# Gated attention and FFN on eight cores: a later start for GpSimd's weight sums, attention tiles rectified in one run, an earlier flag read

## The edit

Four edits of order, none of the arithmetic. GpSimd waits for all 16 normalised tiles before its first weight sum. ScalarE rectifies the four tiles of the second unit one after another and copies product 1 away afterwards. TensorE turns the tokens two products earlier in the half stage, and VectorE's order follows (half hidden tiles 2 and 3 come later among the turned sums). TensorE reads the mask flag into a register after the second of four query products, and branches on it after the fourth.

```diff
-    TURN_Z3_AFTER = ("p", 2, 2, 1)
+    TURN_Z3_AFTER = ("p", 1, 3, 1)
...
             pool.wait_ge(down_checked, DOWN_LOADS)
+            pool.wait_ge(z_ready, 4 * TILES)
             for c in range(HB):
                 weight_sums(c)
...
-            attended(1, 0)
-            attended(1, 1)
+            for j in range(TILES):
+                attended(1, j)
             act.wait_ge(down_checked, DOWN_LOADS)
-            act.wait_ge(first_product, 1)
-            nc.scalar.activation(kept_first(0, 0), half_tile(0, 0), copy).then_inc(first_kept, 1)
-            attended(1, 2)
-            act.wait_ge(first_product, 2)
-            nc.scalar.activation(kept_first(1, 0), half_tile(0, 1), copy).then_inc(first_kept, 1)
-            attended(1, 3)
+            keep_first(0)
             keep_first(1)
             square_root(3)
...
                 half_hidden(0)
                 half_hidden(1)
-                parts(half_pieces[1][:6])
-                half_hidden(2)
+                parts(half_pieces[1][:4])
                 dve.wait_ge(z3_turned, TILES)
                 dve.wait_ge(z0_ready, DC)
                 for i in range(2):
                     turned_sum(by_tile(t1[:, i, :]), z1[:, i], by_tile(z0[:, i, :]), 0)
-                parts(half_pieces[1][6:])
-                half_hidden(3)
+                parts(half_pieces[1][4:])
+                half_hidden(2)
                 for i in range(2):
                     turned_sum(by_tile(t2[:, i, :]), z1[:, 2 + i], by_tile(t1[:, i, :]), i + 1)
                 for i in range(2):
                     turned_sum(t3[:, i, :], t2[:, i, :], z0[:, i, :], i + 3)
+                half_hidden(3)
                 dve.wait_ge(turned_hi_done, 2)
...
-            for e in range(DC):
-                query(0, e)
+            query(0, 0)
+            query(0, 1)
+            pe.wait_ge(flag_set, 1)
+            mask_flag = pe.value_load(general[0][0:1, 0:1], min_val=0, max_val=1)
+            query(0, 2)
+            query(0, 3)
...
-            pe.wait_ge(flag_set, 1)
-            with pe.If(pe.value_load(general[0][0:1, 0:1], min_val=0, max_val=1) == 1):
+            with pe.If(mask_flag == 1):
                 attention(True)
```

## The program it belongs to

```python
def reference(x, ctx_1024, mask_1xSxS2_ff0, g_xattn, g_ffn, ...):
    # x, ctx: (8, 1024, 512); Wq, Wk, Wv: (512, 512); wg, wu: (1536, 512); wd: (512, 1536)
    q = _layernorm(x)
    qp, kp, vp = relu(q @ Wq + bias_q), relu(ctx @ Wk + bias_k), relu(ctx @ Wv + bias_v)
    logits = relu(qp @ kp.T) / sqrt(512) + mask
    x = x + tanh(g_xattn[0]) * relu(logits @ vp)
    h = silu(_layernorm(x) @ wg.T) * (_layernorm(x) @ wu.T)      # weights times 1/127
    return x + tanh(g_ffn[0]) * (h @ wd.T)
```

## Baseline

| what | before |
|---|---|
| median of 3 runs | 253.76 us (253.31 to 254.38) |
| profiled execution, time / span of its slowest core | 253.4 us / 251.6 us |
| busy share of TensorE, VectorE, ScalarE, GpSimd | 96%, 69%, 46%, 24% |
| granted TensorE clock, slowest core | 0.998 |
| share of TensorE in the chain that ended last | 89% |
| half stage on TensorE | 123.80 us to 150.31 us |
| `turn_z3` on TensorE, first start | 136.67 us |
| GpSimd: `weight_sums` for blocks 0 and 1 | 125.06 us to 136.24 us |

### Its profile

The page is one execution under the profiler, slowest core; times in us unless marked ns, Lnnn a source line. Parts: engine busy times, 40 slices in busy tenths (PEclk is TensorE's granted clock), DMA queues, the critical chain, the costliest instruction groups (busy, mean ns, idle before and its releaser), DMA issues.

```text
span 251.6 us, 2998 instructions; the slowest of 8 cores (249.6 to 251.6 us)
## 1 busy us (share of the span) xinstructions
PE 241.2 (96%) x1076; PEld 198.1 (79%) x1076; DVE 172.5 (69%) x265; ACT 114.5 (46%) x198; POOL 59.8 (24%) x77
## 2 busy tenths in 40 slices
PE   3999999999999899999998989999999999999994
PEld 1788888888888688888786868888888888888883
DVE  3556794767948899993289888988988799113111
ACT  3556363742344515263256297767567577000000
POOL 0209002115000000000996000658769300000000
PEclk9999999999999999999999999999999999999999
DMA  5999998989990000000000000000000790004121
GB/s 166 306 362 371 274 275 256 299 208 234 322 331 35 5 3 0 0 3 1 8 0 3 0 3 0 1 0 0 3 0 0 192 305 7 0 3 167 42 83 42
DMA packets 9944, 27.11 MB, mean 108 GB/s; under 512 B 816, under 2 KB 1072, under 8 KB 9920
## 3 DMA queue, kind: packets, MB, share of 16 engines
q0 software_dynamic: 4512, 13.18, 18.5%
q1 hardware_dynamic: 5408, 13.63, 16.8%
HBM read 24.71 MB, written 2.10 MB: 107 GB/s over the span
## 4 chain that ended last, share of the span: by engine, by line
PE 89%; DVE 3%; ACT 3%; issue 2%; DMA 1%; DVEq 0%; SPq 0%; ACTq 0%
PE banks L1169 7%; PE banks L1170 7%; PE acc L1015 6%; PE acc L1017 6%; PE acc L1016 6%; PE banks L1017 6%; PE banks L1015 6%; PE banks L1016 6%; PE acc L1169 6%; PE acc L1170 5%; PE acc L1238 4%; PE acc L1237 4%; PE banks L1238 4%; PE banks L1237 4%; PE banks L1063 2%; PE banks L1110 2%
## 5 line engine op out<-in xcount | busy, mean ns | idle before, releaser
L415 POOL TENSOR_TENSOR staged<-turned 128x512 f32<-128x512 f32 x4 | 5.0, 1280 | 59.1 <-DVE turned L658 59.1
L1238 PE MATMUL banks<-gate_up,value_hidden 128*128 128x512 f32 x48 | 18.7, 389 | 0.0
L878 DVE SCALAR_TENSOR_TENSOR rows<-acc,small,rows 128x512 f32<-128x512 f32 (+1 forms) x5 | 3.1, 642 | 18.1 <-PE acc L1238 18.1
L687 DVE TENSOR_REDUCE small<-gate_up 128x1 f32<-128x1536 f32 x8 | 13.8, 1742 | 0.0
L463 ACT ACTIVATE key_query<-staged 128x512 fp32r<-128x512 f32 x8 | 4.9, 632 | 19.2 <-PE acc L1017 14.0
L1015 PE MATMUL acc<-shared,key_query 128*128 128x512 f32 x32 | 13.0, 406 | 0.6 <-issue 0.6
L1169 PE MATMUL acc<-turned,gate_up 128*128 128x512 f32 x32 | 12.7, 396 | 1.0 <-ACT mask_rows L561 1.0
L467 ACT ACTIVATE turned<-banks 128x512 fp32r<-128x512 f32 x12 | 6.5, 596 | 14.4 <-PE banks L1063 14.4
L1015 PE MATMUL acc<-value_hidden,key_query 128*128 128x512 f32 x32 | 12.6, 395 | 0.0
L1017 PE MATMUL acc<-shared,key_query 128*128 128x512 f32 x32 | 12.5, 391 | 0.0
L1016 PE MATMUL acc<-shared,key_query 128*128 128x512 f32 x32 | 12.5, 390 | 0.0
(11 more groups left out here) (188 smaller groups left out, 712.3 us busy)
## 6 DMA issues: line engine op xcount, KB each, us to landing
mask_rows<-mask_t_dram SPq DMA_DIRECT2D x4, 1024.0 KB, 9.3
gate_up<-wu_t_dram POOLq DMA_DIRECT2D x4, 768.0 KB, 12.5
ffn_down<-wd_t_dram POOLq DMA_DIRECT2D x3, 1024.0 KB, 8.8
gate_up<-wg_t_dram POOLq DMA_DIRECT2D x4, 768.0 KB, 10.5
gate_up<-wd_t_dram POOLq DMA_DIRECT2D x4, 768.0 KB, 10.5
rows<-second_in_dram SPq DMA_DIRECT2D x4, 512.0 KB, 8.0
rows<-x_dram SPq DMA_DIRECT2D x8, 256.0 KB, 12.7
out_dram<-rows SPq DMA_DIRECT2D x7, 256.0 KB, 2.1
```

Source lines behind the costliest of these rows:

```text
L415: pool.tensor_tensor(z0[:, i, :], z_hi[:, i, :].bitcast(f32), z_lo[:, i, :].bitcast(f32), ALU.add).then_inc(z0_ready, 1)
L687: nc.vector.tensor_reduce(weight_max[:, DOWN_LOADS + i:DOWN_LOADS + i + 1], gate_up_piece(gate_up_order[i])[1].bitcast(f32), AX.X, ALU.max ...
L1238: last = mm(tile[:, :], hid_lo(b, c)[:, cols], down_again[c], start=False, stop=(c == HC - 1))
```

## Timing with the edit

Faster: a run takes 1.0% less time than it did.

| | before | after |
|---|---|---|
| median of 6 runs | 253.55 us (253.28 to 254.42) | 251.27 us (250.64 to 251.62) |
| ratio, 95% interval | | 0.990 (0.988 to 0.992) |
| spans of the eight cores | 249.6 to 251.6 us | 246.6 to 249.8 us |
| first query product to first FFN product, median of 8 cores | 48.15 us | 47.5 us |
| half stage on TensorE, median of 8 cores | 26.4 us | 24.7 us |

The time fell by 2.3 us. In the traces 0.65 us of it lie between the query products and the start of the FFN and 1.7 us in the half stage. Ratios leave out executions in which a die lags or that lie over 1.5% above the fastest, which for two of the kernels tried leaves out part of their own behaviour, so the medians given are over all executions, and so are the counts of late cores, but for one execution of 266.4 us in which a whole die lagged at a lower clock.

The account below looks back on a forecast made before the run. TensorE was taken to bound the kernel. Gains of 1.2 + 1.0 + 0.3 us less 0.4 us given back made 2.1 us, so 251.6 us, range 250.7 to 253.0 us.

Parts of the forecast that it names:

- The wait of 1.2 us inside the turning of the tokens: TensorE's half-stage wait for half hidden tile 1 goes, with normalisation at 1.9 us instead of 6.53 us: 1.2 us gained.
- The wait of 1.0 us for a copy on ScalarE: Later in the half stage, copies of product 1 come near 143 us, before TensorE wants them: 1.0 us gained.
- The mask flag: At the mask branch, reading the flag early saves 0.3 us of 0.6 us of issue; the jump stays.
- What is given back: Half hidden tile 3 behind t3 may come late, and first-block margins are only some 0.3 us: 0.4 us lost.
- The way to no gain that the forecast named: Six turned sums from SBUF each grow 0.6 us, first block waits over 2 us: 253.9 us; within 0.5% given 0.18.
- How the two engines meet: VectorE's sums from SBUF alone: 1.22 us each under GpSimd, against 0.64 us without.

## Afterwards

### Why the prediction was right, and where it was off

The forecast was 251.6 us, in a range of 250.7 to 253.0 us; 251.27 us were measured. The main cause is the one forecast: TensorE, which bounds the kernel, had three short idle stretches and lost them, less one new one. It comes to 0.65 us between the query products and the FFN (48.15 to 47.5 us) and 1.7 us in the half stage, where products 1 and 2 are made (26.4 to 24.7 us); the time fell by 2.3 us. Step by step:

- **The wait of 1.2 us inside the turning of the tokens: right, and worth more than counted.** It hung on four normalising operations of VectorE, forecast to fall from 6.53 us to 1.9 us once GpSimd was held back until they are done (the hold); they took 1.92 us. With this hold alone in the kernel before, the wait was gone, the half stage fell from 26.4 us to 25.0 us, that is by 1.45 us, and the kernel took 0.997 (0.995 to 0.999) of its time.
- **The wait of 1.0 us for a copy on ScalarE: right, and worth more than counted.** Forecast: the copies come near 143 us, before TensorE wants them. They came at 142.53 us. With the turning alone put back two products later this wait was back on all eight cores, and the half stage took 24.95 us, 1.25 us more than the 23.7 us of a kernel with neither this wait nor another.
- **What a wait costs: mis-sized.** The forecast took the idle times as the profile shows them. They count from the shown end of the last matmul, 0.39 us after its start, while matmuls start every 0.23 us; and the second matmul behind a wait comes 0.34 us after the first. So each of these waits cost about 0.25 us more than its idle time.
- **The mask flag: mis-sized.** 0.3 us were counted of 0.6 us, the figure of one core (0.2 to 0.6 us on the eight), because the jump stays. With the flag read two query products earlier the idle time at this branch is gone on all traced cores; from the first query product to the FFN that is worth 0.65 us. A kernel without the edit (the hold alone) still took 48.2 us there, and kernels in which the hold, ScalarE's order or the turning was undone, but not the early read, took 47.4 to 47.6 us. The early read was never undone alone.
- **What is given back: mis-sized the other way.** 0.4 us were counted, for a half hidden tile behind the sums t3 and for thin margins of the first block. In the changed kernel the block never waited. The way to no gain that the forecast named, all six sums from SBUF slowed and a block late by over 2 us, did not come, since only the two sums t3 ran under GpSimd; the tile behind them cost a wait of 0.7 us on six of eight cores, and 1.0 us of the stage. With the tile moved ahead of t3 the wait was gone, the half stage took 23.7 us, and the kernel 250.10 us against 251.45 us of the change on the same chip.
- **The sum: near in part by luck.** As measured the terms are 1.45 + 1.25 + 0.65 - 1.0 = 2.35 us, where 1.2 + 1.0 + 0.3 - 0.4 = 2.1 us were forecast. The gains were counted 0.85 us too small and the loss 0.6 us. (2.1 us under the 253.76 us of before is 251.7 us; it was written as 251.6 us.)
- **How the two engines meet: the picture was wrong.** The forecast treated GpSimd as something that makes each VectorE operation 0.6 us slower. What the runs show is two outcomes. Either the engines take turns, or VectorE stands still until GpSimd's run of operations ends. Before the change all eight cores had the second: the first of the four normalising operations took 5.0 to 5.2 us on each, and on the slowest core, where it began at 131.36 us, GpSimd ends at 136.24 us and the whole normalisation at 137.89 us. After the change the first of the two sums t3 has it on six of eight cores, and is bounded only because GpSimd's run ends at 142.00 us.

The forecast also took the hold for what removes the first wait. In the new order a typical core doesn't need it: with the hold taken out of the changed kernel, 12 of 16 traced cores had no wait at all in the half stage (23.6 to 23.7 us), and 4 had a normalisation of 8.7 to 9.1 us and a stage of 26.7 to 29.9 us. With eight cores to a run, some core was over 2.9 us above the median of its eight in 20 of 24 executions, and the kernel gained nothing (254.40 us against 253.75 us before). With the hold no core was that far off in any of the 12 executions of the changed kernel that were timed, whose medians were 251.27 and 251.45 us. So the hold makes the typical core about 1 us slower and takes away the slow one. Something like it holds for ScalarE's rectification of the four attention tiles in one run: with its old order put back the traced cores took 24.3 us in the stage, but in 20 of 24 executions some core was over 2.9 us above the median, and the kernel took 253.99 us against 253.75 us. That the early rectification helps because it brings GpSimd's run forward, so that it ends soon after t3 begins, fits these numbers and was not seen in a trace. What decides between the two outcomes stays open: without the hold, a normalisation begun 0.375 us into a GpSimd operation stood for 7.6 us, and one begun 0.39 us into such an operation took turns.

The Trainium skill, SBUF — State Buffer, section "SBUF: two separate sides", calls the port pair that VectorE and GpSimd share an exclusive lock: whichever starts first of a VectorE operation in a two-port mode, or with two inputs in SBUF against a GpSimd operation that reads it, and the GpSimd operation, gets it for the whole instruction, and the other blocks. The traces agree in which operations suffered: the normalisation and t3, all in SBUF, did, while sums with an input in PSUM stayed at 0.64 us each. They differ in how long: the blocked operation stood for 7.7 us, over the ten GpSimd operations of 0.7 us that were left of the run, and not for one; here the measurement decides.

### What to carry to other kernels

Where VectorE and GpSimd both work from SBUF, price the overlap as a stand until GpSimd's whole run of back-to-back operations ends, and place the run so that what VectorE does during it is either fed from PSUM or not on TensorE's path. When the metric is the slowest of eight cores, look at all cores of a trace and at the spans of every execution: an edit that looks worthless or harmful on a typical core may be what keeps one core in four from being 3 to 6 us late. After such a change, look for the operation that is first in line behind the contended one; moving it ahead was worth 1.35 us here, 1.0 us of it in the half stage. And price a wait of TensorE by the starts of its matmuls and not by the idle time shown: 0.7, 1.0 and 1.2 us of idle time cost 1.0, 1.25 and 1.45 us.

### What the runs showed of the hardware

- One VectorE operation that takes 0.54 us undisturbed stood for 7.7 us while GpSimd ran at its full pace (1.44 us for a pair), and on other cores of the same execution the same meeting cost VectorE 1.3 to 1.8 us in all and GpSimd 0.7 us.
- Single waits of TensorE of 1.2, 1.0 and 0.7 us in the half stage left its granted clock at 1.00. Two waits close together, 2.6 to 2.9 us in all, were traced on four cores, and the clock fell on two of them. With 1.7 us and 1.2 us it was 0.62 from 135 to 140 us and 0.70 from 140 to 145 us, that is partly at the lower level of 1.2 GHz, and the half stage took 29.9 us; with 1.6 us and 1.2 us on another core it stayed at 1.00 (26.9 us). With 1.3 us twice it was 0.69 from 135 to 140 us on one core (28.3 us) and 1.00 on another of the same execution (26.7 us). So idle time of 2.9 us cost 6.2 us against the 23.7 us of the undisturbed cores. At the start of the kernel waits of 1.6 us and 3.4 us left it at 1.00.
- A read of a flag into TensorE's registers in the middle of a row of products left no idle time in the trace, while the read right at the branch left 0.2 to 0.6 us idle on every core.
